# Graph attention with an expert FFN: visits by chunks of edges with 64 nodes each, node state in DRAM

## What was changed

A visit is now one fixed chunk of eight tiles, against the 64 nodes that begin at the chunk's least destination; a chunk whose destinations span more than 64 nodes gets further visits, 64 nodes on each. The edges are padded in front, so that the last chunk ends with the last edge. The partitions hold 64 nodes twice: heads 0 and 1 in the lower half, heads 2 and 3 in the upper. Since visits now overlap at any node, the running maxima, sums and xr terms live in DRAM: each visit loads xr rows, and loads and stores maxima and sums in order, by direct DMAs that SyncE issues. Two xr matmuls do the work of three (the second has the last term in the lower partitions against zeros above), four spread copies that of eight, the second one-hot moves from ACT to DVE, and the sums are two matmuls of 130 columns for each tile. The state is written to DRAM ahead of the visits and read back behind them.

```diff
-    MAXV = NT * NCH + U
+    WN = 64
+    NW = -(-N // WN)
+    MAXV = NCH * NW + U
+    MH = MAXV // 2
+    VOID = NT * P
+    ROWS = (NT + 1) * P
...
-        ROW_BANK = (4, 6, 5)
+        ROW_BANK = (6, 4, 5, 6)
+        Z_BANK = 5
         xl_dram = nc.dram_tensor("xl_rows", (NT * P, XW), F32, kind="Internal").ap()
+        xr_dram = nc.dram_tensor("xr_rows", (ROWS, 3 * HID), BF16, kind="Internal").ap()
+        acc_dram = nc.dram_tensor("acc_rows", (ROWS, SUMS), F32, kind="Internal").ap()
+        m_dram = nc.dram_tensor("max_rows", (ROWS, HEADS), F32, kind="Internal").ap()
         comp_dram = nc.dram_tensor("comp_rows", (NT, P, COMP), F32, kind="Internal").ap()
...
+            def sp_edges(at):
+                v, u = at.v, at.u
+                c, b = chunk_of(sp, v), base_of(sp, v)
                 sp.wait_ge(idx_seen, v + 1)
                 sp.wait_ge(idx_free, v + 1)
-                sp.sem_inc(idx_turn, 1)
+                sp.sem_inc(sp_turn, 1)
                 sp.dma_start(idx[u], src[:, bass.ds(c, T)]).then_inc(idx_in[u], 16)
                 sp.wait_ge(drow_free, v + 1)
+                sp.sem_inc(sp_turn, 1)
                 sp.dma_start(drow, dst[bass.ds(c * P, CH)].rearrange("(o n) -> o n", o=1).broadcast_to((P, CH)))\
                     .then_inc(drow_in, 16)
-
-            run_visits(sp, lambda at, after, then: sp_front(at), lambda at, before, after, then: sp_front(at), lambda at: None)
+                sp.dma_start(dst_c[u], dst_cols[:, bass.ds(c, T)]).then_inc(drow_in, 16)
+                sp.wait_ge(xr_free, v + 1)
+                sp.sem_inc(sp_turn, 1)
+                sp.dma_start(xr_w[u][0:WN, :, :].rearrange("p s n -> p (s n)"), xr_dram[bass.ds(b, WN), 0:2 * HID]).then_inc(xr_in[u], 16)
+                sp.dma_start(xr_w[u][WN:P, 0, :], xr_dram[bass.ds(b, WN), 2 * HID:3 * HID]).then_inc(xr_in[u], 16)
+
+            def halves(dram, b, w):
+                return [dram[bass.ds(b, WN), a * w:(a + 1) * w] for a in range(2)]
+
+            def load_maxima(b):
+                for a, rows in enumerate(halves(m_dram, b, HH)):
+                    sp.dma_start(m_w[a * WN:(a + 1) * WN, :], rows).then_inc(m_in, 16)
+
+            def store_maxima(v, b):
+                sp.wait_ge(m_ready, v + 1)
+                sp.sem_inc(sp_turn, 1)
+                for a, rows in enumerate(halves(m_dram, b, HH)):
+                    sp.dma_start(rows, m_n[a * WN:(a + 1) * WN, :]).then_inc(m_out, 16)
+
+            def load_sums(b):
+                for a, rows in enumerate(halves(acc_dram, b, HH * SLOT)):
+                    sp.dma_start(acc_w[a * WN:(a + 1) * WN, :], rows).then_inc(acc_in, 16)
+
+            def store_sums(v, b):
+                sp.wait_ge(acc_ready, v + 2)
+                sp.sem_inc(sp_turn, 1)
+                for a, rows in enumerate(halves(acc_dram, b, HH * SLOT)):
+                    sp.dma_start(rows, acc_w[a * WN:(a + 1) * WN, :]).then_inc(acc_out, 16)
+
+            def sp_front(at, after, then):
+                sp_edges(at)
+                sp.dma_start(m_dram.rearrange("(t p) h -> p t h", p=P), m_all).then_inc(m_out, 16)
+                sp.dma_start(acc_dram.rearrange("(t p) n -> p t n", p=P), acc_all.rearrange("p t h s -> p t (h s)")).then_inc(acc_out, 16)
+                sp.wait_ge(m_out, 16)
+                load_maxima(base_of(sp, 0))
+                sp.wait_ge(acc_out, 16)
+                sp_edges(after)
+                sp_edges(then)
+
+
+            def sp_both(at, before, after, then):
+                if then is not None:
+                    sp_edges(then)
+                b_sum, b_before, b = base_of(sp, before.v - 1), base_of(sp, before.v), base_of(sp, at.v)
+                store_maxima(before.v, b_before)
+                sp.wait_ge(m_out, 32 * before.v + 48)
+                sp.sem_inc(sp_turn, 1)
+                load_maxima(b)
+                store_sums(before.v - 1, b_sum)
+                sp.wait_ge(acc_out, 32 * before.v + 48)
+                sp.sem_inc(sp_turn, 1)
+                load_sums(b_before)
+
+            def sp_last(at):
+                b_sum, b = base_of(sp, at.v - 1), base_of(sp, at.v)
+                store_sums(at.v - 1, b_sum)
+                sp.wait_ge(acc_out, 32 * at.v + 48)
+                sp.sem_inc(sp_turn, 1)
+                load_sums(b)
+                store_sums(at.v, b)
+                sp.wait_ge(acc_out, 32 * at.v + 80)
+                sp.sem_inc(sp_turn, 1)
+
+            with nc.allow_non_contiguous_dma(reason="two numbers of a node"):
+                run_visits(sp, sp_front, sp_both, sp_last)
             phase(sp, 2)
+            for g in range(NG):
+                sp.dma_start(acc_all[:, 2 * g:2 * g + 2, :, :].rearrange("p t h s -> p t (h s)"),
+                             acc_dram[2 * g * P:(2 * g + 2) * P, :].rearrange("(t p) n -> p t n", p=P)).then_inc(acc_back[g], 16)
             sp.dma_start(wq_s, wq_t.rearrange("(k p) n -> p k n", p=P)).then_inc(fw2_in, 16)
             sp.dma_start(wg_s, wg_t.rearrange("(k p) n -> p k n", p=P)).then_inc(fw2_in, 16)
...
+                pool.wait_ge(idx_in[u], 16 * n + 16)
+                pool.wait_ge(wg_ready[0], v + 1)
+                pool.wait_ge(wg_ready[1], v + 1)
+                pool.tensor_tensor(pace_pool[:, u:u + 1], zero_pool[:], zero_pool[:], ALU.add).then_inc(idx_seen, 1)
+                for t in range(T):
+                    pool.indirect_dma_start(gath[u][:, t, :], None, xl_dram[:, :],
+                                            bass.IndirectOffsetOnAxis(ap=idx[u][:, t:t + 1], axis=0)).then_inc(g_in[u][t // HT], 16)
 
             run_visits(pool, lambda at, after, then: pool_front(at), lambda at, before, after, then: pool_front(at), lambda at: None)
...
             def act_rows(v):
                 act.wait_ge(fold_done, v + 1)
-                for k in range(2 * HEADS):
-                    i, j = k // NJ, k % NJ
-                    rows = score_r[:, j // 2, :].rearrange("p (h f n) -> p h f n", h=HEADS, f=2)[:, 2 * i:2 * i + 2, j % 2, :]
-                    act.wait_ge(bc_ps, 8 * v + k + 1)
-                    act.activation(rows, banks(ROW_BANK[k % 3]).rearrange("p (h n) -> p h n", h=2), ACT.Copy)\
-                        .then_inc(bc_copied, 1)
+                for j in range(NJ):
+                    act.wait_ge(bc_ps, NJ * v + j + 1)
+                    act.activation(score_r[:, j, :, :].rearrange("p i n -> p (i n)"), banks(ROW_BANK[j]), ACT.Copy).then_inc(bc_copied, 1)
...
-            def act_edge_hots(at):
-                act.wait_ge(dcol_ready, at.v + 1)
-                act.wait_ge(ohe_free, at.v + 1)
-                hots = oh_e[at.par]
-                for t in range(T):
-                    act.activation(hots[:, t, :], iota_row[:], ACT.Abs, bias=dcol_c[at.u][:, t:t + 1])
-                act.drain()
-                act.activation(hots, hots, ACT.Relu, scale=-1.0, bias=one_act[:]).then_inc(ohe_ready, 1)
 
...
+            dve.tensor_reduce(kc[:, 1:2], ps[0:NCH, 7, P:2 * P], AX.X, ALU.min)
+            dve.drain()
+            dve.tensor_scalar(kc[:, 1:2], kc[:, 1:2], float(N), None, ALU.min)
+            dve.drain()
+            dve.tensor_tensor(kc[:, 0:1], kc[:, 0:1], kc[:, 1:2], ALU.subtract)
+            dve.drain()
+            dve.tensor_scalar(count[0:NCH, :], steps[0:NCH, :], kc[:, 0:1], None, ALU.is_le)
+            dve.drain()
+            dve.tensor_reduce(kc[:, 2:3], count[0:NCH, :], AX.X, ALU.add)
+            dve.drain()
             dve.sem_inc(bnd_ready, 1)
...
+            dve.tensor_scalar(base_p, visits_n, float(WN), base_0, ALU.mult, ALU.add)
...
+            dve.tensor_tensor(base_p.rearrange("p (b v) -> p b v", b=2), base_p.rearrange("p (b v) -> p b v", b=2), ps[:, 4:6, 0:MH], ALU.add)
...
+            dve.tensor_copy(visits[0:1, 0, 1:MAXV + 1], base_p[0:1, :])
...
             def dve_one_hots(at):
-                v, w, c, par = at.v, at.w, at.c, at.par
-                dve.wait_ge(drow_in, 16 * v + 16)
-                dve.tensor_scalar(oh_d[at.u], drow, win_node[:, bass.ds(w, 1)], None, ALU.is_equal)
-                dve.tensor_scalar(xr_w[par].rearrange("p s n -> p (s n)"), xr3[:, bass.ds(w, 1), :, :].rearrange("p o s n -> p (o s n)"),
-                                  1.0, None, ALU.mult).then_inc(ohd_ready, 1)
-                dve.tensor_scalar(dcol_c[at.u], dcol[:, bass.ds(c, T)], win_base[:, bass.ds(w, 1)], -1.0, ALU.subtract, ALU.mult)\
-                    .then_inc(dcol_ready, 1)
+                v, u = at.v, at.u
+                base = base_p[:, bass.ds(v, 1)]
+                dve.wait_ge(drow_in, 32 * v + 32)
+                dve.tensor_scalar(dcol_c, dst_c[u], base, None, ALU.subtract)
+                dve.tensor_scalar(oh_d[u], drow, base, node_in, ALU.subtract, ALU.is_equal)
+                dve.drain()
+                dve.tensor_tensor(oh_e[u], dcol_c.rearrange("p (t o) -> p t o", o=1).broadcast_to((P, T, WN)),
```

(181 more changed lines are left out.)

214 lines of the change are left out of this document (82 added, 132 removed).

## What the kernel has to compute

```python
dst = jnp.minimum((1250 * jax.random.uniform(key, (40000,)) ** 2.0).astype(jnp.int32), 9999)
order = jnp.argsort(dst, stable=True)
...
xl = (x @ Wl).reshape(n, H, D)          # H = 4 heads, D = 64
xr = (x @ Wr).reshape(n, H, D)
msg = xl[src] + xr[dst]
act = jnp.where(msg > 0, msg, 0.2 * msg)
e = jnp.einsum('ehd,hd->eh', act, att)
m = jax.ops.segment_max(e, dst, num_segments=n)
p = jnp.exp(e - m[dst])
denom = jax.ops.segment_sum(p, dst, num_segments=n)
alpha = p / (denom[dst] + 1e-16)
out = jax.ops.segment_sum(alpha[..., None] * xl[src], dst, num_segments=n)
return out.reshape(n, 256) @ W_up
```

## The kernel as it stood

| what | value |
|---|---|
| time, median of 3 (lowest, highest) | 1723.08 us (1719.01, 1723.09) |
| profiled execution: its own time, span | 1725.27 us, 1723.4 us |
| first and last event of the edge stage: first edge index load issued, last sums added | 124.69 us, 763.15 us |
| busy in the stretch 400 to 600 us | PE 180.74, DVE 157.09, ACT 154.15, POOL 146.89 us |
| granted TensorE clock there | 1.00 |
| one DMA issued by SyncE in that stretch | 0.33 us |

### Its profile

The page is one execution under the profiler, slowest core; times in us unless marked ns, Lnnn a source line. Parts: engine busy times, 40 slices in busy tenths (PEclk is TensorE's granted clock), DMA queues, the critical chain, the costliest instruction groups (busy, mean ns, idle before and its releaser), DMA issues.

```text
span 1723.4 us, 26275 instructions
## 1 busy us (share of the span) xinstructions
PE 1545.5 (90%) x8329; PEld 1030.2 (60%) x8329; DVE 1220.7 (71%) x3387; ACT 587.6 (34%) x1156; POOL 448.9 (26%) x467
## 2 busy tenths in 40 slices
PE   2957988899889988877799999998999999999997
PEld 1633555555555555544587779765676766666673
DVE  6664777777777777756276867778686877686773
ACT  0104777777777777742211111101110000000000
POOL 0008777777777777400000000000000000000000
PEclk9987999999999999988899999999999999999999
DMA  5015444434444444322100000341122121111131
GB/s 194 0 46 146 126 113 114 116 112 111 115 120 120 117 111 114 81 88 108 49 15 28 14 27 14 126 151 47 51 90 90 41 90 42 41 41 42 43 112 46
DMA packets 51854, 140.19 MB, mean 81 GB/s; under 512 B 14492, under 2 KB 18076, under 8 KB 51808
## 3 DMA queue, kind: packets, MB, share of 16 engines
q0 software_dynamic: 21120, 63.66, 13.7%
q1 hardware_dynamic: 30688, 75.95, 12.6%
HBM read 127.22 MB, written 12.35 MB: 81 GB/s over the span
## 4 chain that ended last, share of the span: by engine, by line
PE 49%; DVE 3%; PEld 1%; issue 1%; ACT 1%; DVEq 0%; PEldq 0%; DMA 0%; ACTq 0%; SPq 0%
PE ps L1518 15%; PE ps L1500 14%; PE ps L1461 12%; PE ps L1483 3%; PE ps L1428 3%; PE ps L1470 1%; PE ps L1509 1%; DVE arena L1199 1%; DVE arena L1207 1%; PEld ps L1500 1%; PE ps L1437 1%; PEld ps L1483 0%; ACT arena L645 0%; DVE xs L1065 0%; DVE xs L1225 0%
## 5 line engine op out<-in xcount | busy, mean ns | idle before, releaser
L1518 PE MATMUL ps<-slot,arena 128*128 128x512 f32 x480 | 212.4, 601 | 5.3 <-DVE arena L1219 2.9
L1500 PE MATMUL ps<-arena,slot 128*128 (+2 forms) x960 | 206.6, 376 | 2.9 <-ACT arena L696 2.9
L588 ACT ACTIVATE arena<-ps 128x512 bf16<-128x512 f32 x352 | 189.9, 592 | 46.4 <-PE ps L1353 46.4
L517 POOL DMA_INDIRECT arena<-xl_rows,arena x176 | 189.3, 1076 | 46.7 <-issue 40.8
L517 POOL DMA_INDIRECT slot<-xl_rows,arena x176 | 187.6, 1066 | 46.7 <-issue 40.8
L1500 PEld LDWEIGHTS ps<-arena,slot 128*128 128x128 f32 x960 | 182.7, 191 | 23.4 <-issue 3.7
L1199 DVE SCALAR_TENSOR_TENSOR arena<-arena 128x128 f32<-128x128 f32 x640 | 171.5, 346 | 13.1 <-DMA arena<-comp_rows 8.6
L1377 PE MATMUL ps<-arena 128*128 128x260 f32 x704 | 170.2, 394 | 2.4 <-DVE arena L983 2.4
L1518 PEld LDWEIGHTS ps<-slot,arena 128*128 128x128 f32 x480 | 92.7, 194 | 116.0 <-issue 112.4
L1309 PE MATMUL ps<-arena 128*128 128x512 bf16 x528 | 134.2, 391 | 20.6 <-DVE arena L944 20.6
L1377 PEld LDWEIGHTS ps<-arena 128*128 128x128 f32 x704 | 132.2, 193 | 32.2 <-issue 9.7
(11 more groups left out here) (243 smaller groups left out, 2243.4 us busy)
## 6 DMA issues: line engine op xcount, KB each, us to landing
arena<-comp_rows SPq DMA_DIRECT2D x40, 576.5 KB, 3.7
arena<-in_dst SPq DMA_DIRECT2D x44, 512.0 KB, 4.2
slot<-in_down_t POOLq DMA_DIRECT2D x3, 2048.0 KB, 8.6
slot<-in_up POOLq DMA_DIRECT2D x3, 2048.0 KB, 8.8
comp_rows<-arena SPq DMA_DIRECT2D x10, 576.5 KB, 3.0
xs<-in_x SPq DMA_DIRECT2D x4, 1024.0 KB, 10.3
out<-xs SPq DMA_DIRECT2D x4, 1024.0 KB
arena<-xl_rows,arena POOLq DMA_INDIRECT x176
```

The lines of the kernel that those rows point to most:

```text
L517: pool.indirect_dma_start(gath[u][:, t, :], None, xl_dram[:, :], bass.IndirectOffsetOnAxis(ap=idx[u][:, t:t + 1], axis=0)).then_inc(g_in[u ...
L588: act.activation(rows, banks(ROW_BANK[k % 3]).rearrange("p (h n) -> p h n", h=2), ACT.Copy)\
L1500: last = pe.matmul(banks(6, 2)[:, j * GT:j * GT + n], dn_s[q][:, k, j * P:(j + 1) * P], hg[:, k, :], start=(k == 0), stop=(k == KD - 1))
L1518: last = pe.matmul(banks(2 + 2 * i + n), v_t[:, b, i * P:(i + 1) * P], up_s[q][:, b, n * 512:(n + 1) * 512], start=(b == 0), stop=(b == EB ...
```

## Measured

Slower: a run takes 10.4% more time than it did.

The changed kernel takes 1900.47 us (median; 1897.09 to 1906.45), against 1723.09 us: a ratio of 1.104, with a 95% interval of 1.100 to 1.107. It is slower by 177 us.

A forecast was written before the change was run, and what follows sets the result against it. PE was taken to bound the edge stage before, SyncE's ordered traffic after. Visits save 44 x 13.9 - 40 x 12.2 = 124 us, one-time state traffic adds 35: 1723 - 124 + 35 = 1634 us, range 1580 to 1705.

The forecast's parts named there:

- TensorE bounds the stage before: Edge stage before the change: PE busy for nine tenths of 13.9 us a visit, so it bounds the stage.
- The arithmetic of a visit shrinks, the two halves of the sums overlap, and TensorE needs 10.5 to 11 us a visit: PE work per visit: destination matmuls lose 1.0 us, row spreading half, sums up to half of 3.8 us.
- SyncE's ordered traffic is the new limit: Edge stage after: SyncE, waiting for one store of maxima and one of sums each visit, becomes the limit.
- That limit is 12.2 us a visit: SyncE's visit: thirteen issues at 0.33 us, two waits of about 3.1 us and register work, about 12 us, taken as 12.2.
- The visits fall from 44 to 40: Edge loop: 40 visits if nearly every chunk spans at most 64 nodes; one chunk over would make 44 again.
- 35 us once, for writing the state ahead of the visits and reading it back: Around the edge stage: stores of xr rows, sums and maxima ahead and read-back behind, partly hidden, add 35 us.
- The strongest way to the other side: Edge stage: state landings of 4 us or more, 14 us a visit, 44 visits, about 1762 us; slower overall had 0.09.
- TensorE's lower granted clock: Experiments' rival for the changed edge stage: TensorE at granted clock 0.75 sets the pace; no chance given.
- the small packets of the new loads slow the gathers: Experiments' rival for the changed edge stage: many small packets slow GpSimd's gathers, 8.9 us a visit; no chance given.

## Review

### Why the prediction was wrong

The change was forecast to save 89 us, 1634 us in all, and it took 1900.47 us against 1723.09, slower by 10.4%. A visit is one pass over 1,024 edges. The main cause is that every visit's maxima and sums now pass through DRAM in order, in one serial stream of SyncE, and that this stream takes 17.7 us a visit where a visit took 13.9 us. The stream of a visit, added up for one of 17.8 us, is thirteen DMA issues (8.1 us with small gaps), five register loads from the visit table with the loop's step (4.0 us), and two waits (5.7 us): one until the stored maxima have landed, before the next maxima are loaded, and the same for the sums. With the stores and loads of maxima and sums left out and all arithmetic kept, the kernel took 1645.58 us; with the loads reading a second copy in DRAM that no visit stores to, so that the two waits could be taken away, it took 1696.84 us; with the five loads of edges and xr rows issued by ScalarE instead it took 1818.84 us; with five more register loads a visit on SyncE it took 2025.84 us.

Point by point:

- *TensorE bounds the stage before.* It was busy for nine tenths of it, at a granted clock of 0.99, and SyncE waited 345 of 400 us for VectorE. The rows agree, but no run tested it.
- *The arithmetic of a visit shrinks, the two halves of the sums overlap, and TensorE needs 10.5 to 11 us a visit.* Right as to the work: the sums fell from 3.8 to 2.0 us a visit, at a granted clock of 1.00 before and, but for one visit of 21, after. But TensorE was busy for 12.4 us of each visit, as before, because it ran a good part of the rest at 1.2 GHz; a destination matmul took 620 ns where it had taken 383. With the state traffic left out its clock was 0.94 and it was busy for 10.1 us a visit. That kernel, at 11.5 us a visit, shows what the arithmetic is worth: 77 us under the kernel before.
- *SyncE's ordered traffic is the new limit.* The mechanism was right. From 300 to 700 us GpSimd waited 125.8 us for the source indices that SyncE loads and VectorE 75.7 us for the maxima, while SyncE waited for no engine, only for its own stores.
- *That limit is 12.2 us a visit.* This is the step that failed most: it is 17.7 us. The two waits were forecast at 6.2 us and measured 5.7 us. The thirteen issues were put at 0.33 us each, 4.3 us, the duration of an issue in the kernel before. The issues of state take 0.61 us from one to the next, and with their gaps all thirteen come to 8.1 us. The register loads and the loop's step were what was left of the 12 us, about 1.5 us. They are five loads at 0.58 us, and with the rest of the two gaps 4.0 us. So the error is 44 x (17.7 - 12.2) = 242 us, and it lies in what SyncE does itself, 3.8 us a visit in the issues and 2.5 us in the register loads, not in the waits for DRAM.
- *The visits fall from 44 to 40.* Wrong, and the prediction had named the risk: the last chunk spans 65 nodes, so there are 41 visits, which the loop's turns of four round to 44. At the forecast pace that is 4 x 12.2 = 49 us. With one turn left out, which leaves 40 visits and omits the last edges of node 1249, the kernel took 1852.06 us, so 40 visits would not have made it faster than before either.
- *35 us once, for writing the state ahead of the visits and reading it back.* Measured 10.6 us outside the stage, 3.2 ahead of it and 7.4 behind it, and 6.1 us more inside it before the first sums. Counting only what is outside, this term was too high by about 24 us. 49 + 242 - 24 = 267 us, against a miss of 266 us. That it closes so well is luck: the 6.1 us are left out, and so is that the last visits, with no edges to load, took only 15.7 and 12.3 us.
- *The strongest way to the other side* was 44 visits and a chain through DRAM at 14 us a visit, 1762 us. It had the right sign and place, but it looked for the time in slower landings, and the two waits together came out half a microsecond under their forecast.

What fell: that TensorE's lower granted clock, 0.75 in the stage, sets the pace. With the two waits taken away and every matmul there, the pace went to 12.7 us and the clock to 0.88; with the state traffic left out it was 11.5 us and 0.94. The Trainium skill, page "TensorE: Matmul & The Clock Gate", section "What's actually happening", says that the clock is granted by how busy TensorE has been of late. By that rule the fall follows from the waiting, and the runs agree: in a visit of the changed kernel TensorE ran at 1.00, waited 3.44 us for new maxima and then ran at 0.50. That the small packets of the new loads slow the gathers also fell as a main cause: a gather took 1.13 us for 1.07, about 0.5 us for the eight of a visit.

The waits cannot simply be dropped. The Trainium skill, page "DMA: Bandwidth & Descriptors", section "Two DMAs through the same engine are not ordered", says that a DMA that reads what another wrote must be issued after the first one's completion semaphore. That is what the two waits of 3.4 and 2.3 us are. The same page of the Trainium skill, section "Anatomy of one DMA — SWDGE (gpsimd) path", puts most of the fixed time of about 2 us of a DMA that GpSimd issues into its completion. The waits here, for DMAs that SyncE issued, are of that size and above; what they are made of no run here shows.

### What to carry to other kernels

When a change moves state to DRAM, write the issuing queue's stream as if it were an engine: every issue, every register load and every blocking wait of one iteration, in order, and compare the sum with the iteration. Take the issue time from a DMA of the same shape, measured from one start to the next. If that sum is the longest, take waits and loads off that queue first, and before adding work units by data, count the units for the real data, with the rounding of the loop.

### What the runs showed of the hardware

- A register load from SBUF on SyncE costs 0.58 us of its stream (five more a visit: 125 us over 43 visits). The Trainium skill, page "DMA: Bandwidth & Descriptors", section "Latency and other measured facts", gives about 600 ns as the floor of a `tensor_load`. If that is the instruction behind this register load, the run agrees.
- One DMA issue of SyncE took 0.33 to 0.38 us for the loads of indices and destinations, 0.48 to 0.50 us for 64 xr rows, and 0.52 us for 64 rows of state, 0.61 us from one start to the next. Which property of the transfer makes the difference was not tested.
- Two issues of 64 rows of 8 bytes took 1.2 us, and SyncE then waited 3.4 us for them; one issue of both halves, with the halves outermost in DRAM, took 0.7 us and was followed by a wait of 5.2 us. With all four transfers of state merged so, fewer DMAs were slower: 1988.95 us for 1900.47.
- Pairs of fp32 matmuls with 64 stationary columns each, whose outputs lie in different halves of the partitions, ran side by side: 32 instructions with 130 moving columns took 2.0 us, where 16 with 260 had taken 3.8 us, at a granted clock of 1.00 in both.
- The granted TensorE clock averaged 0.75 in the stage of the changed kernel, a mix of 1.2 and 2.4 GHz: from 300 to 700 us TensorE waited 2.2 to 6.7 us in each visit for new maxima, and the 3 us behind that wait ran at 0.50 in 18 of 22 visits. Before it averaged 0.99. It did not set the pace, since SyncE never waited for an engine.
